# A cheaper norm, masks four pairs ahead at slab ends, and single last loads in a decayed graph sum

## The chip, the cores and the metric

One core of a Trainium2 chip runs the whole kernel. The metric is device time in microseconds (us). The profile shows one execution: TensorE (PE, its weight loads apart as PEld), VectorE (DVE), ScalarE (ACT), GpSimd (POOL), and SyncE (SP), which issues the large loads.

## The reference

```python
N, D_IN, D_OUT, MAX_NEIGH, DECAY = 8192, 64, 64, 100, 0.5
support = x @ weight
mask = (adj != 0)
rank = cumsum(mask, axis=1); deg = rank[:, -1:]
k = minimum(deg, MAX_NEIGH); pos = rank - (deg - k)
w = mask * where(pos > 0, DECAY ** (k - pos), 0)
x = layernorm(x + w @ support + bias)        # over 64 columns, eps 1e-5
```

So every neighbour of a row weighs one half for each neighbour that stands after it. The adjacency is 8192 x 8192 in float32, 268 MB, and each element is used once.

## The kernel before, in words

The rows of the adjacency are split into two chains (`c` = 0, 1) of four slabs; a slab is 1024 rows. Within a slab the neighbours are worked off from the last to the first, in 32 steps. A step takes one pair of blocks of 128 neighbours (HI and LO) in both chains. There are 128 steps `i`, 32 to a slab: steps 32, 64 and 96 begin a slab.

For a pair and a chain, VectorE makes two masks of 128x1024 from the loaded float32 blocks (`compare`, L496 and L498). It then subtracts from the last rows of the HI mask what the earlier steps have counted (`carry`, L516; at a slab's beginning L512). TensorE counts with triangular matrices (L734, L738). ScalarE turns the counts into the bits of the weights 2^-count (`weigh`, L451 for LO, L449 for HI, once each for a chain). TensorE multiplies them with the support into `acc` (L766). A step ends, in this text, when ScalarE has made the second chain's HI weights.

At a slab's end come the neighbours at block borders (`count_left_over`, L751 to L773), `keep_last` (L522), the residual (`add_x`, L598), a turn of the sums by 16 small matmuls a chain (`turn_sums`, L780, with the constants `both_parts`), and the layer norm. The norm's pieces stand on VectorE in the next slab, one behind a step: from step 4 of it for chain 0 and from step 9 for chain 1 (`NORM_FIRST`). GpSimd raises the variance to the power -1/2 (`invert`, L399), stores the result, and saves one row of each mask by a small DMA (L415). The last slab's norm follows the last step.

The adjacency comes through a ring of four tiles of 2 MB. A unit is one load: two pairs of one chain (2 MB), at the start and at the end one pair (1 MB). SyncE issues a load when the masks of the unit that had its place are made (L276). There are seven mask buffers for each chain. `compared_by` says up to which pair the masks are to be made before the carries of a step: with `AHEAD` 4 before step i these are the masks of pair i + 3, with 1 only those of pair i. Before, `AHEAD` is 4 in the first slab, then 3, 2 and 1 in the last. VectorE works strictly in its written order, so a compare that waits for its load holds back the carries behind it.

Before step 0 TensorE makes the support in 8 steps (L816); after `SPREAD_IN` of them it spreads the scales, which VectorE takes.

Of the kernel before, what the change touches and what calls it, by code (L numbers as in the profile page):

```python
def bass_decayed_graph_layernorm(nc, x_columns, adj_blocks, weight, bias, out):
# [42 lines left out]
    AHEAD = [4, 3, 2, 1]  # L44
# [6 lines left out]
    NORM_FIRST = (4, 9)  # L51
# [23 lines left out]
    SPREAD_IN = 6  # L75
# [4 lines left out]
    ADDED, TURNED, STATS, MOMENTS, VAR, CENTRED, SCALED = range(1, 8)  # L80
    NORM = SCALED

    with ExitStack() as ctx:
# [42 lines left out]
        halves = [sb(f"halves{c}", [P, TILES, 6], fp32) for c in CS]  # L126
        moments = [sb(f"moments{c}", [P, TILES, 2], fp32) for c in CS]
# [3 lines left out]
        offset = sb("offset", [P, TILES], fp32)  # L131
# [71 lines left out]
        offset_made = sem("offset_made")  # L203
        scaled_last = sem("scaled_last")
# [25 lines left out]
        units += [(c, i, TWO) for i in range(TWO, STEPS - UNITS, TWO) for c in CS]  # L230
        units += [(c, i, 1) for i in range(STEPS - UNITS, STEPS) for c in CS]
# [5 lines left out]
        def compared_by(i):  # L237
            j = min(STEPS, i + AHEAD[min(i // PAIRS, SLABS - 1)]) - 1
            return max(masks_made.index((j, c)) for c in CS) + 1
# [20 lines left out]
        def after_turn(slab, made):  # L260
            return slab * NORM + made - (slab == SLABS - 1)
# [5 lines left out]
        @block.sync  # L267
        def _(sp):
            def load(u):
                c, i, pairs = units[u]  # L270
                ring, first, loaded, _ = place(u)
                for v in there_before(u):
                    c_before, i_before, pairs_before = units[v]
                    sp.wait_ge(mask_ready[c_before], i_before + pairs_before)
                g, k = divmod(i, TWO)
                sp.dma_start(ring[:, first:first + 2 * pairs, :],  # L276
                             of_groups[c * SLABS * GROUPS + g, :, 2 * k:2 * (k + pairs), :])\
                  .then_inc(loaded, 16)

            def load_left(slab):  # L280
                if slab > 0:
                    sp.wait_ge(turns_made[1], slab)

                for c in CS:
                    for k in range(2):
                        for b, p in ((HI, P - 1), (LO, 0)):
                            sp.dma_start(left_adj[4 * c + 2 * k + b::8, :],
                                         adj_blocks[c * SLABS + slab, :, p, 2 * k + b, :])\
                              .then_inc(left_loaded, 16)

            sp.dma_start(w_twice[0::PARTS, :], weight).then_inc(w_loaded, 16)
            sp.dma_start(x_cols[:, :], x_columns.rearrange("d (h n) -> (d h) n", n=HALF)).then_inc(cols_loaded, 16)
            for u in range(len(units)):
                load(u)
                c, i, pairs = units[u]
                if c == CHAINS - 1 and i % PAIRS == X_LOAD:
                    load_left(i // PAIRS)
            for c in CS:  # L300
                if c == 0:
                    sp.wait_ge(scaled_last, TILES)
                else:
                    sp.wait_ge(norm_steps[c], after_turn(SLABS - 1, SCALED))
                sp.dma_start(out[c * SLABS + SLABS - 1, :, :, :], y[c][:, :, :])\
                  .then_inc(stored_last[c], 16)
            for c in CS:
                sp.wait_ge(stored[c], (SLABS - 1) * 16)
                sp.wait_ge(stored_last[c], 16)

        @block.gpsimd
        def _(pool):
# [112 lines left out]
            for i in range(STEPS):  # L425
# [4 lines left out]
                for c in CS:  # L430
                    if slab > 0 and n == NORM_FIRST[c] + 3:
                        invert(slab - 1, c)
# [6 lines left out]
        def _(act):  # L439
# [39 lines left out]
            act.wait_ge(offset_made, 1)  # L479
            act.wait_ge(stored[0], (SLABS - 1) * 16)  # L480
            for t in range(TILES):
                act.activation(y[0][:, t, :], turned_of(0)[:, t, :], ACT.Identity, bias=offset[:, t:t + 1],
                               scale=inv[0][:, t:t + 1]).then_inc(scaled_last, 1)

        @block.vector
        def _(dve):
# [86 lines left out]

            def scale_residual():
                dve.wait_ge(scales_made, 1)
                dve.tensor_scalar(residual[:, :], parity[:, :], back_scale, None, ALU.mult).then_inc(residual_made, 1)
                dve.tensor_scalar(both_parts[:, :], both_parts[:, :], down_scale, None, ALU.mult)\
# [31 lines left out]
            def find_halves(slab, c, tiles):  # L609
                if slab < SLABS - 1:  # L610
                    dve.wait_ge(norm_steps[c], slab * NORM + TURNED)
                else:
                    dve.wait_ge(turns_made[c], SLABS)
                of = y[c] if slab < SLABS - 1 else turned_of(c)
                for t in tiles:
                    now = dve.bn_stats(halves[c][:, t, :], of[:, t, :])
                if t == TILES - 1:
                    now.then_inc(norm_steps[c], 1)

            def find_moments(slab, c):  # L620
                dve.wait_ge(norm_steps[c], after_turn(slab, STATS))
                for t in range(TILES):
                    now = dve.bn_aggr(moments[c][:, t, :], halves[c][:, t, :])
                now.then_inc(norm_steps[c], 1)
                dve.wait_ge(norm_steps[c], after_turn(slab, MOMENTS))
                dve.tensor_scalar(var[c][:, :], moments[c][:, :, 1], EPS, None, ALU.add)\  # L626
                   .then_inc(norm_steps[c], 1)

            def centre(slab, c):
                dve.wait_ge(norm_steps[c], after_turn(slab, VAR))  # L630
                dve.tensor_tensor(y[c][:, :, :], y[c][:, :, :] if slab < SLABS - 1 else turned_of(c),
                                  moments[c][:, :, 0:1].broadcast_to([P, TILES, D]), ALU.subtract)\
                   .then_inc(norm_steps[c], 1)

            def scale(slab, c):
                dve.wait_ge(norm_steps[c], after_turn(slab, CENTRED))
                dve.wait_ge(inverted[c], slab + 1)
                dve.tensor_tensor(y[c][:, :, :], y[c][:, :, :],
                                  inv[c][:, :].rearrange("p (t a) -> p t a", a=1).broadcast_to([P, TILES, D]),
                                  ALU.mult).then_inc(norm_steps[c], 1)  # L640


            norm = [lambda slab, c: find_halves(slab, c, range(TILES // 2)),
                    lambda slab, c: find_halves(slab, c, range(TILES // 2, TILES)),
                    find_moments, centre, scale]
# [32 lines left out]
            for i in range(3, STEPS):  # L678
# [15 lines left out]
                for c in CS:  # L694
                    if slab > 0 and n == 1:
                        add_x(slab - 1, c)
                    if slab > 0 and 0 <= n - NORM_FIRST[c] < len(norm):
                        norm[n - NORM_FIRST[c]](slab - 1, c)
# [5 lines left out]
            for c in CS:  # L704
                for part in norm[:3]:
                    part(SLABS - 1, c)
            dve.wait_ge(inverted[0], SLABS)
            dve.scalar_tensor_tensor(out=offset[:, :], in0=moments[0][:, :, 0], scalar=-1.0,
                                     in1=inv[0][:, :], op0=ALU.mult, op1=ALU.mult).then_inc(offset_made, 1)
            dve.wait_ge(stored[1], (SLABS - 1) * 16)  # L710
            for part in norm[3:]:
                part(SLABS - 1, 1)
# [169 lines left out]
```

## Time and profile before

| | |
|---|---|
| median of 3 runs | 699.02 us (698.13 to 702.75) |
| the profiled execution | 699.33 us |
| its span | 697.5 us |
| TensorE busy | 618.2 us, 89% |
| VectorE busy | 577.4 us, 83% |
| ScalarE busy | 531.7 us, 76% |
| DMA | 272.66 MB read, 394 GB/s over the span |
| mean granted TensorE clock | 0.978 |

Three engines and the DMA are all nearly full, so shares over the span tell little. What counts is which of them is late in which stretch. A table of stretches with busy time and GB/s tells that; the timelines tell where a step ends.

### The profile page before, as it was taken

How to read it: one execution, taken by the hardware profiler on the slowest of the kernel's cores; microseconds unless marked ns; L12 is line 12 of the kernel's file. 1: busy time of each engine (PE TensorE's matmuls, PEld its weight loads, DVE VectorE, ACT ScalarE, POOL GpSimd, SP SyncE). 2: the span in 40 equal slices, each digit the busy share in tenths (PEclk: the TensorE clock that was granted, in tenths of full speed). 3: DMA queues.
4: the chain of work that ended last, by engine and by line, in shares of the span. 5: the costliest groups of instructions: out<-in, count | busy, mean ns of one | idle time of the engine just before them, and what ended most of it. 6: DMA issues, size and time to landing. Idle time of an engine off the chain costs nothing.

```text
span 697.5 us, 8706 instructions
## 1 busy us (share of the span) xinstructions
PE 618.2 (89%) x2794; PEld 266.2 (38%) x2794; DVE 577.4 (83%) x970; ACT 531.7 (76%) x535; POOL 150.1 (22%) x198
## 2 busy tenths in 40 slices
PE   4698689889899999889899999969989999987994
PEld 4333234333335434333335433323334443433342
DVE  3998997777878999688888899868878899977874
ACT  0687569678787888678787888868777898887893
POOL 5011232112111323112110233211210133211111
PEclk9899899999999999999999999999999999999998
DMA  8999999999999999999999999999999999999950
GB/s 318 432 424 424 427 428 374 414 427 421 429 424 397 383 425 426 359 424 424 426 425 413 396 413 429 390 404 424 427 425 382 374 402 427 425 372 425 417 211 31
DMA packets 25693, 275.87 MB, mean 395 GB/s; under 512 B 6960, under 2 KB 6960, under 8 KB 8368
## 3 DMA queue, kind: packets, MB, share of 16 engines
q1 hardware_dynamic: 20832, 273.18, 95.0%
q0 software_dynamic: 4576, 2.11, 1.1%
q8 instruction: 23, 0.38, 0.2%
q14 instruction: 22, 0.18, 0.1%
q10 hardware_dynamic: 240, 0.02, 0.0%
HBM read 272.66 MB, written 2.10 MB: 394 GB/s over the span
## 4 chain that ended last, share of the span: by engine, by line
DMA 41%; PE 29%; DVE 21%; issue 5%; ACT 2%; DVEq 1%; SPq 0%; ACTq 0%
DMA adj_ring<-in_adj_blocks 40%; PE count L738 11%; PE acc L766 10%; DVE mask L498 7%; DVE mask L516 6%; DVE mask L496 5%; PE count L734 5%; PE acc L780 2%; DMA x_cols<-in_x_columns 1%; ACT wts L451 1%; PE count L816 1%; DVE support L582 1%; ACT wts L449 1%; DVE sums L598 1%; ACT wts_left L456 0%
## 5 line engine op out<-in xcount | busy, mean ns | idle before, releaser
L451 ACT ACTIVATE wts<-count,shift 128x1024 uint16<-128x1024 f32 x256 | 281.3, 1114 | 124.5 <-PE count L738 124.4
L766 PE MATMUL acc<-wts,support 128*128 128x512 bf16 x1024 | 303.3, 383 | 0.2 <-DVE y L606 0.2
L449 ACT ACTIVATE wts<-count 128x1024 uint16<-128x1024 f32 x256 | 248.6, 1020 | 9.2 <-PE count L738 8.6
L496 DVE TENSOR_SCALAR mask<-adj_ring,absent 128x1024 bf16<-128x1024 f32 x256 | 192.7, 753 | 67.0 <-DMA adj_ring<-in_adj_blocks 56.3
L415 POOL DMA_DIRECT2D rows<-mask x128 | 112.3, 877 | 524.4 <-DVE mask L516 497.8
L738 PE MATMUL count<-mask,count_all 128*128 128x512 bf16 x512 | 156.3, 387 | 51.0 <-DVE mask L516 51.0
L498 DVE TENSOR_SCALAR mask<-adj_ring 128x1024 bf16<-128x1024 f32 x256 | 184.5, 721 | 0.0
L516 DVE TENSOR_TENSOR mask<-mask,wts 32x1024 bf16<-32x1024 bf16 x248 | 166.1, 686 | 21.0 <-ACT wts L451 14.9
L734 PE MATMUL count<-mask,count_lo 128*128 128x512 bf16 x512 | 154.9, 385 | 2.9 <-ACT wts L449 2.0
L738 PE MATMUL count<-mask,count_hi 128*128 128x512 bf16 x512 | 155.0, 385 | 1.9 <-ACT wts L451 1.8
L766 PEld LDWEIGHTS acc<-wts,support 128*128 128x128 f16 x1024 | 100.8, 99 | 123.7 <-issue 4.8
L738 PEld LDWEIGHTS count<-mask,count_all 128*128 128x128 bf16 x512 | 46.0, 99 | 127.0 <-DVE mask L516 80.8
L734 PEld LDWEIGHTS count<-mask,count_lo 128*128 128x128 bf16 x512 | 49.4, 98 | 66.8 <-ACT wts L449 20.9
L738 PEld LDWEIGHTS count<-mask,count_hi 128*128 128x128 bf16 x512 | 41.6, 99 | 82.2 <-ACT wts L451 65.1
L399 POOL TENSOR_TENSOR inv<-var,minus_half 128x8 f32<-128x8 f32 x8 | 15.6, 1953 | 12.3 <-DVE var L626 12.2
L780 PE MATMUL acc<-both_parts,sums 128*128 128x64 f32 x128 | 15.4, 274 | 1.2 <-DVE sums L598 1.1
L780 PEld LDWEIGHTS acc<-both_parts,sums 128*128 128x128 f32 x128 | 15.1, 192 | 3.2 <-DVE sums L598 2.6
L816 PE MATMUL count<-w_parts,x_cols 128*128 128x128 f32 x32 | 6.1, 377 | 10.4 <-DMA x_cols<-in_x_columns 10.4
L598 DVE SCALAR_TENSOR_TENSOR sums<-x_cols,residual,acc 128x1024 f32<-128x1024 f32 x8 | 9.9, 1278 | 5.1 <-PE acc L773 5.1
L461 ACT ACT_TABLE_LOAD x1 | 1.3, 1283 | 12.5 <-PE count L816 12.5
L816 PEld LDWEIGHTS count<-w_parts,x_cols 128*128 128x128 f32 x32 | 5.9, 289 | 10.3 <-issue 10.3
L546 DVE TENSOR_REDUCE largest_row<-x_cols 128x1 f32<-128x4096 f32 x1 | 4.4, 4419 | 6.5 <-DMA x_cols<-in_x_columns 6.5
(88 smaller groups left out, 109.6 us busy)
## 6 DMA issues: line engine op xcount, KB each, us to landing
adj_ring<-in_adj_blocks SPq DMA_DIRECT2D x122, 2048.0 KB, 15.4
adj_ring<-in_adj_blocks SPq DMA_DIRECT2D x12, 1024.0 KB, 14.1
x_cols<-in_x_columns SPq DMA_DIRECT2D x1, 2048.0 KB, 8.8
rows<-mask POOLq DMA_DIRECT2D x128, 4.0 KB, 5.9
sums<-in_adj_blocks SPq DMA_DIRECT2D x32, 64.0 KB, 12.6
out<-y POOLq DMA_DIRECT2D x6, 256.0 KB, 8.5
out<-y SPq DMA_DIRECT2D x2, 256.0 KB, 2.2
bias_sb<-in_bias ACTq DMA_DIRECT2D x2, 0.2 KB, 5.5
```

Source lines behind the costliest of these rows:

```text
L415: pool.dma_start(rows[slab % 2][CHAINS * n:CHAINS * (n + 1), :], mask[i % MASKS][P - 1:P, HI, :, :]).then_inc(row_saved[i % MASKS], 16)
L449: act.activation(bits, count[c][:, :], ACT.Relu, scale=float(FIELD)).then_inc(wts_ready[c], 1)
L451: act.activation(bits, count[c][:, :], ACT.Relu, bias=shift[:, 0:1], scale=float(FIELD))\
L496: dve.tensor_scalar(mask[j][:, HI, c, :], ring[:, first + HI, :], 0.0, absent[:, 0:1], ALU.not_equal, ALU.add)
L498: dve.tensor_scalar(mask[j][:, LO, c, :], ring[:, first + LO, :], 0.0, None, ALU.not_equal).then_inc(mask_ready[c], 1)
L516: dve.tensor_tensor(of, of, wts[c][e % WTS][WINDOW, :], ALU.subtract).then_inc(carried[c], 1)
L598: dve.scalar_tensor_tensor(out=sums[c][:, :], in0=x_cols[:, slab * ROWS:(slab + 1) * ROWS], scalar=residual[:, c:c + 1], in1=acc[c][:, :], ...
L734: mm(counts[h], count_lo[:, :], m[:, LO, c, h * BANK:(h + 1) * BANK], start=True, stop=False)
L738: now = mm(counts[h], (count_all if b == LO else count_hi)[:, :], m[:, HI, c, h * BANK:(h + 1) * BANK], start=b == HI, stop=True)
L766: mm(halves_of(acc[c])[h], support[:, place_of(n), b, :, :].rearrange("p d s -> p (d s)"), wts[c][e % WTS][:, h * BANK:(h + 1) * BANK], st ...
L780: now = mm(acc[c][:, t * D:(t + 1) * D], sums[c][:, t * P:(t + 1) * P], both_parts[:, :], start=True, stop=True)
L816: now = mm(prep_bank[s][:, t * P:(t + 1) * P], x_cols[:, column:column + P], w_parts[:, :, :].rearrange("p h d -> p (h d)"), start=True, s ...
```

## The change

The norm no longer uses the statistics instructions. `both_parts` gets 1/64 subtracted before it is scaled, so that the turn gives values with their mean already taken off. VectorE squares them, sums the squares over 64 columns, makes the variance, and scales: pieces at steps 0, 1 and 4 after `NORM_FIRST`. For the last slab ScalarE squares out of PSUM, and VectorE scales both chains. `AHEAD` becomes a table by step: 4 up to 99, 3 from 100, 2 from 108, 1 from 116. The last eight pairs are loaded singly, where it was four. `SPREAD_IN` goes from 6 to 4.

```diff
-    AHEAD = [4, 3, 2, 1]
+    AHEAD = ((0, 4), (100, 3), (108, 2), (116, 1))
+    SINGLE = 8
-    NORM_FIRST = (4, 9)
+    NORM_FIRST, NORM_AT = (4, 9), (0, 1, 4)
-    SPREAD_IN = 6
+    SPREAD_IN = 4
...
-        units += [(c, i, TWO) for i in range(TWO, STEPS - UNITS, TWO) for c in CS]
-        units += [(c, i, 1) for i in range(STEPS - UNITS, STEPS) for c in CS]
+        units += [(c, i, TWO) for i in range(TWO, STEPS - SINGLE, TWO) for c in CS]
+        units += [(c, i, 1) for i in range(STEPS - SINGLE, STEPS) for c in CS]
...
-            j = min(STEPS, i + AHEAD[min(i // PAIRS, SLABS - 1)]) - 1
+            j = min(STEPS, i + [ahead for first, ahead in AHEAD if i >= first][-1]) - 1
...
-                    if slab > 0 and n == NORM_FIRST[c] + 3:
+                    if slab > 0 and n == NORM_FIRST[c] + 2:
                         invert(slab - 1, c)
...
-            act.wait_ge(offset_made, 1)
-            act.wait_ge(stored[0], (SLABS - 1) * 16)
-            for t in range(TILES):
-                act.activation(y[0][:, t, :], turned_of(0)[:, t, :], ACT.Identity, bias=offset[:, t:t + 1],
-                               scale=inv[0][:, t:t + 1]).then_inc(scaled_last, 1)
+            for c in CS:
+                act.wait_ge(turns_made[c], SLABS)
+                act.activation(squares[c][:, :, :], turned_of(c), ACT.Square).then_inc(squared_last[c], 1)
...
-                dve.tensor_scalar(both_parts[:, :], both_parts[:, :], down_scale, None, ALU.mult)\
+                dve.tensor_scalar(both_parts[:, :], both_parts[:, :], 1.0 / D, down_scale, ALU.subtract, ALU.mult)\
...
+            def square(slab, c):
+                dve.wait_ge(norm_steps[c], slab * NORM + TURNED)
+                dve.tensor_tensor(squares[c][:, :, :], y[c][:, :, :], y[c][:, :, :], ALU.mult)\
+                   .then_inc(norm_steps[c], 1)
+
+            def find_var(slab, c):
...
+                dve.tensor_reduce(means[c][:, :], squares[c][:, :, :], AX.X, ALU.add).then_inc(norm_steps[c], 1)
+                dve.wait_ge(norm_steps[c], after_turn(slab, MEANS))
+                dve.tensor_scalar(var[c][:, :], means[c][:, :], 1.0 / D, EPS, ALU.mult, ALU.add)\
                    .then_inc(norm_steps[c], 1)
...
-            norm = [lambda slab, c: find_halves(slab, c, range(TILES // 2)),
-                    lambda slab, c: find_halves(slab, c, range(TILES // 2, TILES)),
-                    find_moments, centre, scale]
+            norm = [square, find_var, scale]
...
             for c in CS:
-                for part in norm[:3]:
-                    part(SLABS - 1, c)
...
+                find_var(SLABS - 1, c)
+            for c in CS:
+                dve.wait_ge(stored[c], (SLABS - 1) * 16)
+                scale(SLABS - 1, c)
```

At the beginning of the last slab VectorE's order was, from the carries of step 95 (`mask4`) on, as follows. `mask5` is pair 96, `mask6` pair 97, `mask0` pair 98; `start` marks the carry of step 96.

```order
L516 TENSOR_TENSOR mask4<-mask4,wts0_2 32x1024
L516 TENSOR_TENSOR mask4<-mask4,wts1_2 32x1024
L512 TENSOR_SCALAR mask5<-mask5,start 32x1024 x2
L522 TENSOR_SCALAR rows0<-wts0_4 32x1024
L522 TENSOR_SCALAR rows0<-wts1_4 32x1024
L496 TENSOR_SCALAR mask6<-adj_ring1,absent 128x1024
L498 TENSOR_SCALAR mask6<-adj_ring1 128x1024
L516 TENSOR_TENSOR mask6<-mask6,wts0_0 32x1024
L496 TENSOR_SCALAR mask0<-adj_ring2,absent 128x1024
L498 TENSOR_SCALAR mask0<-adj_ring2 128x1024
L516 TENSOR_TENSOR mask6<-mask6,wts1_0 32x1024
```

The same place on VectorE now; `mask1` is pair 99, `mask2` pair 100, `mask3` pair 101.

```order
L512 TENSOR_TENSOR mask4<-mask4,wts0_2 32x1024
L512 TENSOR_TENSOR mask4<-mask4,wts1_2 32x1024
L492 TENSOR_SCALAR mask1<-adj_ring3,absent 128x1024
L494 TENSOR_SCALAR mask1<-adj_ring3 128x1024
L508 TENSOR_SCALAR mask5<-mask5,start 32x1024
L492 TENSOR_SCALAR mask2<-adj_ring0,absent 128x1024
L494 TENSOR_SCALAR mask2<-adj_ring0 128x1024
L508 TENSOR_SCALAR mask5<-mask5,start 32x1024
L518 TENSOR_SCALAR rows0<-wts0_4 32x1024
L518 TENSOR_SCALAR rows0<-wts1_4 32x1024
L492 TENSOR_SCALAR mask3<-adj_ring0,absent 128x1024
L494 TENSOR_SCALAR mask3<-adj_ring0 128x1024
```

The compares that stand here are of pairs 99 to 101 and no longer of 97 and 98, and one of them stands ahead of the carry of step 96.

After the last step VectorE had these rows.

```order
L616 BN_STATS halves0<-acc0 128x6 x8
L623 BN_AGGR moments0<-halves0 128x2 x8
L626 TENSOR_SCALAR var0<-moments0 128x8
L616 BN_STATS halves1<-acc1 128x6 x8
L623 BN_AGGR moments1<-halves1 128x2 x8
L626 TENSOR_SCALAR var1<-moments1 128x8
L708 SCALAR_TENSOR_TENSOR offset<-moments0,inv0 128x8
L631 TENSOR_TENSOR y1<-acc1,moments1 128x512
L638 TENSOR_TENSOR y1<-y1,inv1 128x512
```

Now it has these, and ScalarE's two squares stand ahead of them.

```order
L616 TENSOR_REDUCE means0<-squares0 128x8
L618 TENSOR_SCALAR var0<-means0 128x8
L616 TENSOR_REDUCE means1<-squares1 128x8
L618 TENSOR_SCALAR var1<-means1 128x8
L623 TENSOR_TENSOR y0<-acc0,inv0 128x512
L623 TENSOR_TENSOR y1<-acc1,inv1 128x512
```

The statistics of both chains are gone, and chain 0's scaling has moved here from ScalarE.

## Rows read from the trace of the kernel before

**Rows 1.** Waits of SyncE's queue: who, for whom, us, times, longest.

```profile
SPq L276 <- DVE mask L498: 561.2, 118, 8.6
```

**Rows 2.** Stretches: length, busy us and instructions by engine, clock, DMA share, GB/s.

```profile
core 0: us, PE busy (x) PEld busy (x) DVE busy (x) ACT busy (x) POOL busy (x), PEclk, DMA share, GB/s
170.00:200.00 30.00, 27.46 (x124) 11.27 (x123) 24.45 (x39) 24.65 (x26) 5.75 (x7) 1.00 1.01 426
210.00:245.00 35.00, 34.75 (x174) 16.74 (x173) 31.10 (x62) 27.91 (x28) 8.26 (x8) 1.00 0.98 390
...
375.00:410.00 35.00, 34.54 (x165) 15.45 (x164) 31.62 (x63) 28.52 (x29) 8.04 (x8) 1.00 1.00 401
...
530.00:575.00 45.00, 44.50 (x219) 21.09 (x218) 40.97 (x78) 36.67 (x37) 10.64 (x11) 1.00 0.96 380
...
640.00:670.00 30.00, 28.07 (x128) 11.68 (x127) 26.02 (x39) 25.05 (x26) 5.21 (x6) 1.00 1.01 420
```

**Rows 3.** Timeline of VectorE ahead of step 31: start us, us, instruction.

```profile
193.80 0.75 DVE L496 TENSOR_SCALAR mask<-adj_ring,absent 128x1024 bf16<-128x1024 f32 x1 [1.00 <-DMA adj_ring<-in_adj_blocks]
```

**Rows 4.** Timeline of ScalarE: steps 31, 95, 101, 102 and 127.

```profile
198.67 1.93 ACT L449 ACTIVATE wts<-count 128x1024 uint16<-128x1024 f32 x2
...
522.99 1.93 ACT L449 ACTIVATE wts<-count 128x1024 uint16<-128x1024 f32 x2
...
556.32 1.93 ACT L449 ACTIVATE wts<-count 128x1024 uint16<-128x1024 f32 x2
...
560.72 1.93 ACT L449 ACTIVATE wts<-count 128x1024 uint16<-128x1024 f32 x2
...
680.37 1.93 ACT L449 ACTIVATE wts<-count 128x1024 uint16<-128x1024 f32 x2
```

**Rows 5.** Groups by line and shape: count, busy us, mean ns, idle before.

```profile
L496 DVE TENSOR_SCALAR mask<-adj_ring,absent 128x1024 bf16<-128x1024 f32 x256 | 192.7, 753 | 67.0 <-DMA adj_ring<-in_adj_blocks 56.3 <-PE count L738 3.8
L498 DVE TENSOR_SCALAR mask<-adj_ring 128x1024 bf16<-128x1024 f32 x256 | 184.5, 721 | 0.0
...
L616 DVE BATCH_NORM_STATS2 halves<-y 128x6 f32<-128x64 f32 x48 | 7.2, 212 | 0.0
...
L623 DVE BATCH_NORM_AGGREGATE moments<-halves 128x2 f32<-128x6 f32 x64 | 5.1, 155 | 0.1
...
L638 DVE TENSOR_TENSOR y<-y,inv 128x512 f32<-128x512 f32 x7 | 4.8, 687 | 1.0 <-POOL inv L399 1.0
...
L546 DVE TENSOR_REDUCE largest_row<-x_cols 128x1 f32<-128x4096 f32 x1 | 4.4, 4419 | 6.5 <-DMA x_cols<-in_x_columns 6.5
...
L461 ACT ACTIVATE support<-count,scales 128x512 f16<-128x512 f32 x4 | 2.9, 833 | 7.2 <-DVE scales L571 7.2
...
L626 DVE TENSOR_SCALAR var<-moments 128x8 f32<-128x8 f32 x8 | 1.4, 172 | 0.3
```

**Rows 6.** Timeline of VectorE at the third slab end: a carry and the idle before it.

```profile
526.51 0.69 DVE L516 TENSOR_TENSOR mask<-mask,wts 32x1024 bf16<-32x1024 bf16 x1 [1.58 <-ACT wts L451]
```

**Rows 7.** Single loads: chain 1's pairs 98 and 99, and the last of all.

```profile
L276 SPq DMA_DIRECT2D adj_ring<-in_adj_blocks x1: 327/327/327, 511.8 to 511.8; - x1
DMA to landing us min/median/max: 15.1/15.1/15.1
...
L276 SPq DMA_DIRECT2D adj_ring<-in_adj_blocks x1: 432/432/432, 658.0 to 658.0; - x1
...
DMA to landing us min/median/max: 15.3/15.3/15.3
```

**Rows 8.** Timeline of PE in the preparation: the records moved.

```profile
16.25 1.95 PE L816 MATMUL acc<-w_parts,x_cols 128*128 128x128 f32 x16
```

**Rows 9.** Timeline after the last step, all engines.

```profile
685.74 3.79 PE L780 MATMUL acc<-both_parts,sums 128*128 128x64 f32 x32 [0.94 <-DVE sums L598]
...
687.77 1.15 DVE L616 BATCH_NORM_STATS2 halves<-acc 128x6 f32<-128x64 f32 x8 [0.90 <-PE acc L780]
...
689.89 1.66 POOL L399 TENSOR_TENSOR inv<-var,minus_half 128x8 f32<-128x8 f32 x1 [11.97 <-DVE var L626]
...
694.34 0.82 SPq L305 DMA_DIRECT2D out<-y  x2
```

More of the change, by code:

```diff
@@ L78, in bass_decayed_graph_layernorm @@
     LEFT = 2 * PAIRS
-    ADDED, TURNED, STATS, MOMENTS, VAR, CENTRED, SCALED = range(1, 8)
+    ADDED, TURNED, SQUARED, MEANS, VAR, SCALED = range(1, 7)
     NORM = SCALED
@@ L125, in bass_decayed_graph_layernorm @@
         y = [sb(f"y{c}", [P, TILES, D], fp32) for c in CS]
-        halves = [sb(f"halves{c}", [P, TILES, 6], fp32) for c in CS]
-        moments = [sb(f"moments{c}", [P, TILES, 2], fp32) for c in CS]
+        squares = [sb(f"squares{c}", [P, TILES, D], fp32) for c in CS]
+        means = [sb(f"means{c}", [P, TILES], fp32) for c in CS]
         var = [sb(f"var{c}", [P, TILES], fp32) for c in CS]
@@ L202, in bass_decayed_graph_layernorm @@
         inverted = [sem(f"inverted{c}") for c in CS]
-        offset_made = sem("offset_made")
-        scaled_last = sem("scaled_last")
+        squared_last = [sem(f"squared_last{c}") for c in CS]
         stored = [sem(f"stored{c}") for c in CS]
@@ L260, in after_turn @@
         def after_turn(slab, made):
-            return slab * NORM + made - (slab == SLABS - 1)
+            return slab * NORM + made - 2 * (slab == SLABS - 1)
         of_groups = adj_blocks.rearrange("s g p b r -> (s g) p b r")
@@ L300, in _ @@
             for c in CS:
[L301 to L304, printed above, removed]
+                sp.wait_ge(norm_steps[c], after_turn(SLABS - 1, SCALED))
                 sp.dma_start(out[c * SLABS + SLABS - 1, :, :, :], y[c][:, :, :])\
@@ L607, in take_turned @@
                    .then_inc(norm_steps[c], 1)
-            def find_halves(slab, c, tiles):
+            def square(slab, c):
[3 more added lines that the diff above has]
+            def find_var(slab, c):
                 if slab < SLABS - 1:
-                    dve.wait_ge(norm_steps[c], slab * NORM + TURNED)
+                    dve.wait_ge(norm_steps[c], slab * NORM + SQUARED)
@@ L612, in find_halves @@
                 else:
[L613 to L632, printed above, removed]
+                    dve.wait_ge(squared_last[c], 1)
+                dve.tensor_reduce(means[c][:, :], squares[c][:, :, :], AX.X, ALU.add).then_inc(norm_steps[c], 1)
+                dve.wait_ge(norm_steps[c], after_turn(slab, MEANS))
@@ L633, in centre @@
+                dve.tensor_scalar(var[c][:, :], means[c][:, :], 1.0 / D, EPS, ALU.mult, ALU.add)\
                    .then_inc(norm_steps[c], 1)
             def scale(slab, c):
-                dve.wait_ge(norm_steps[c], after_turn(slab, CENTRED))
                 dve.wait_ge(inverted[c], slab + 1)
-                dve.tensor_tensor(y[c][:, :, :], y[c][:, :, :],
+                dve.tensor_tensor(y[c][:, :, :], y[c][:, :, :] if slab < SLABS - 1 else turned_of(c),
                                   inv[c][:, :].rearrange("p (t a) -> p t a", a=1).broadcast_to([P, TILES, D]),
@@ L696, in _ @@
                         add_x(slab - 1, c)
-                    if slab > 0 and 0 <= n - NORM_FIRST[c] < len(norm):
-                        norm[n - NORM_FIRST[c]](slab - 1, c)
+                    if slab > 0 and n - NORM_FIRST[c] in NORM_AT:
+                        norm[NORM_AT.index(n - NORM_FIRST[c])](slab - 1, c)
             for c in CS:
@@ L704, in _ @@
             for c in CS:
-                for part in norm[:3]:
-                    part(SLABS - 1, c)
[L707 to L712, printed above, removed]
+                find_var(SLABS - 1, c)
+            for c in CS:
+                dve.wait_ge(stored[c], (SLABS - 1) * 16)
+                scale(SLABS - 1, c)
         @block.tensor
```

1 line of the change is left out of this document (removed).

## The prediction

> **What bounds the kernel now.** I read the waits of SyncE's queue first, then the table by stretches, the timelines, and the groups by line for prices. The queue that loads the adjacency waits almost only for finished masks [rows 1]: a slot of the ring is refilled when VectorE has compared what lay in it. Where loads lie ready in the queue, 426 GB/s come in and no engine is full (PE 27.5, DVE 24.5, ACT 24.7 us of 30): there the DMA is the bound. At the three slab ends the rate falls to 390, 401 and 380 while PE is all but full (34.75 of 35, 34.54 of 35, 44.50 of 45) [rows 2]: masks come late, loads are issued late, the queue runs shallow. At 426 GB/s these stretches would be shorter by 35 x (1 - 390/426) = 2.96 us, 35 x (1 - 401/426) = 2.05 us and 45 x (1 - 380/426) = 4.86 us.
>
> Two laws follow for when a step ends (the end of ScalarE's second HI weights).
> Tied to DMA: with masks four pairs ahead the carry of step 31 stands behind the compare of pair 34. That compare starts at 193.80, released by its load, the carries follow, and step 31 ends at 198.67 + 1.93 = 200.60: 6.9 us after the landing at 193.7 [rows 3, 4].
> Tied to PE: steps follow at 560.72 - 556.32 = 4.40 us [rows 4], against two loads of 2 MB, 2 x 2.097 MB / 426 GB/s = 9.85 us for two steps, 4.92 each. At a slab's beginning, steps 96 to 101 take 558.25 - 524.92 = 33.33 us, with PE full, for the leftover counts, the turning of the sums and postponed additions.
> From the end of step 95 at 524.92, a third slab tied to PE alone would need 33.33 + 26 x 4.40 = 147.7 us; it took 682.30 - 524.92 = 157.4 us [rows 4]. So 9.7 us of the last slab are waits for masks, with masks only one pair ahead; and 15.2 us of the span of 697.5 us follow step 127.
>
> **The change part by part.**
>
> *Masks four ahead until step 99.* Before, the distance drops by one at each slab end, so that one step makes no masks just there, and every ring slot after it is freed one step, 4.4 us, later. That drop is gone from the first two ends and comes at steps 100, 108 and 116 instead. The dips there held loads back; issued a step earlier they find a queue again. Gain between 0 and 2.96 + 2.05 = 5.0 us; I take 4.5, since PE still falls behind DMA by 33.33 - 6 x 4.92 = 3.8 us at each end, which the queue covers with little over. It costs the compares of one more pair, 2 x (0.753 + 0.721) = 2.9 us of VectorE [rows 5], earlier at the slab end, ahead of carries that PE waits for. VectorE idles there (1.58 us before one carry at the third end [rows 6]), and in the first two slabs the DMA tie hides what is left.
>
> The price is paid in the last slab. Step 95 now stands behind pair 98 and not 96. In before, that load is issued at 511.8 and lands 15.1 us later, at 526.9 [rows 7]; by the DMA law step 95 would end at 526.9 + 6.9 = 533.8, which is 8.9 us later than it did. From there PE is the tie: the masks lie ahead, and each drop of the distance lets a pair's load be 4.9 us later. The 9.7 us of waits go, 8.9 come back as a later start, and I add 0.8 for the carries of step 97, now behind the landing of pair 100. Balance 0.0, between -0.8 (no such delay) and +2.1 (the whole 2.9 shows). So the third dip is no gain of its own: the last slab no longer ends by the DMA. It ends at 533.8 - (gains before pair 98) + 147.7 + 0.8.
>
> *Cheaper norm.* VectorE loses, for each slab and chain, 8 x 0.212 of statistics, 8 x 0.155 of aggregates and the centring, which goes over as many columns as the scale, 0.69: 3.6 us in all. It gains a product over 512 columns (0.69 again) and a sum to 8 values (4.419 us for 4096 columns gives 0.55; I take 0.6) [rows 5]. That is 2.3 us less a chain, 4.6 a slab end. It makes the 4.40 a step good where VectorE has no spare, which the 147.7 already assumes, so it is not counted again; without it the last slab would hold up to 2 us more. The mean goes into the constants of a matmul that runs anyway: 0, bounded by 0.1 either way as its shape is unchanged. The invert moves one step earlier behind a variance that is ready one step earlier: 0; its wait holds back only the saved rows on GpSimd's queue.
>
> *Scales after four preparation steps.* 16 matmul records, 1.95 us [rows 8], go behind the scales. VectorE's first masks and the refill of the first slots come up to that much earlier, but the first loads keep the DMA busy meanwhile: 0 to 1.9, I take 0.5.
>
> *Last eight pairs singly.* 16 loads of 1 MB where there were 4 of 2 MB and 8 of 1 MB. The second pair of a 2 MB load waits a step behind the first; singles take that away when the end is tied to DMA. The last load lands 15.3 us after 657.96, at 673.2 [rows 7], and the end needed 682.3 - 673.2 = 9.1 us where 6.9 do, so 0 to 2.2 us; with the end tied to PE I count 0. Does a smaller load cost rate? In the stretch in which most of the 8 single loads come in the rate is 420 against 426 [rows 2], 0.4 us; 8 more singles cost as much on a DMA that no longer ties the end: 0.
> By the Trainium skill (DMA: Bandwidth & Descriptors, section Bandwidth) a lone 1 MB transfer reaches about 341 GB/s, and transfers should be batched; by its fit of 2 us for each transfer beside the bytes, the four additional ones would add 8 us, an estimate. The trace does not agree for queued loads, 420 GB/s, so it stays out of the sum.
>
> *The tail.* Before: statistics of chain 0 from 687.77, GpSimd's power from 689.89 (1.66 us), stores issued from 694.34, the second 0.4 behind [rows 9]. Now chain 0 squares on ScalarE; the nearest row is 0.833 for 512 columns out of PSUM [rows 5], which I take, with 0.4 to 0.9 as bounds. Then sum 0.6, variance 0.17 [rows 5], power 1.66. Chain 1's sums are turned by 685.74 + 3.79 = 689.53: square to 690.4, sum and variance to 691.25, power after chain 0's to 693.0, the scale, store at 693.8 instead of 694.73. Gain 0.9, between 0.4 and 1.3.
>
> Sum: 4.5 + 0.5 + 0.0 + 0.9 = 5.9 us. The span goes from 697.5 to 691.6; the profiled execution took 699.33, 1.8 more than its span and 0.3 more than the median of 699.02. So 693.4 by the execution, 693.1 by the median: **693.2**. Within 1%, 692.0 to 706.0, is what a measurement here can hardly tell from no change.
>
> **The rivals.**
>
> *Three drops starve the last slab.* Each drop of the distance holds loads back one step, and there are three now, at 100, 108 and 116. Without the old losses the last load would land at 673.2 - 0.5 - 4.5 - 4.86 = 663.3, and the end is the landing + 6.9 = 670.2 plus s for each drop, against PE's 533.8 - 5.0 + 147.7 + 0.8 = 677.3. PE stays the tie while s < 2.4. The dips of before, each with one drop, cost 2.05 to 4.86. At s = 3 step 127 ends at 679.2 and the time is 695.3; from s = 4.3 the kernel is slower than before, and at 4.86 step 127 ends at 684.8: 684.8 + 15.2 - 0.9 + 1.8 = 700.9. For it: the first drop falls into the third slab end. Against it: the later two fall where PE is full but has no extra work. Chance 0.25, of it 0.08 slower than before.
>
> *Four ahead is not reached at the ends*, because VectorE waits for a mask buffer (seven) still being counted. Then there is no early issue and no later start; what stays is the tail, the head and half of what singles can give, 0.9 + 0.5 + 1.1: 696.8. Against it: the first slab runs four ahead already. Chance 0.12.
>
> *PE's floor is lower than its rows.* Then the DMA ties the end: 670.2 plus 3 x 0.5, tail as above: 671.7 + 15.2 - 0.9 + 1.8 = 687.8. It would need steps under 4.40, of which no row tells. Chance 0.06.
>
> *Single loads run at the rate of a shallow queue.* If the 16 single loads came at the 380 GB/s of the third dip, their 16.8 MB would take 44.2 us and not 39.4, 4.8 more; with s = 2 the end is 676.2 + 4.8 = 681.0: 697.1. Against it: the 420 above. Chance 0.04.
> The Trainium skill's rule on batching, cited above, points this way.
>
> **How the numbers follow.** The forecast has 0.53; its own range is 690.5 to 696, from the bounds of the terms. Below 690 lies the low-floor rival and little else, above 698.5 the starving drops at over 4 us: low 690, high 698.5. Faster by over 1% takes four tenths of the forecast and the low floor: 0.28. Slower by over 1% would need more than the dearest rival: 0.03. The same: 0.69.
>
> **What would show it.** Right: about 426 GB/s at the first two slab ends; steps at 4.40 from step 102 on with PE full to the end; step 95 about 7 us after the landing of pair 98; step 127 near 677, 5 us earlier, and more than 7 us after the last landing; the end 14 us after it. Wrong: dips of old size at the first two ends; waits for the adjacency load at VectorE in the last 20 steps; a rate under 410 in the last 30 us of loading; waits of masks for counts.

## The result, and the profile after

| | before | after |
|---|---|---|
| median | 699.87 us (698.13 to 702.75, 22 runs) | 698.06 us (696.98 to 700.35, 22 runs) |
| span of the profiled execution | 697.5 us | 696.4 us |
| step 95 ends | 524.92 | 533.03 |
| last load lands | 673.2 | 674.4 |
| step 127 ends | 682.30 | 682.57 |
| span left after step 127 | 15.2 | 13.8 |

The ratio is 0.9974, with a 95% interval of 0.9965 to 0.9983: the time falls by 0.26%, where 0.8% was forecast. In the profiles step 127 ends 0.3 us later than before and the rest of the span is 1.4 shorter, so what arrived is the shorter tail.

The same stretches as in [rows 2], and one more (240 to 260) that an experiment needs; the columns are those of [rows 2].

```profile
170.00:200.00 30.00, 27.39 (x124) 11.18 (x122) 25.21 (x39) 24.59 (x26) 5.65 (x6) 1.00 1.01 425
210.00:245.00 35.00, 34.50 (x172) 16.42 (x172) 31.30 (x48) 27.55 (x28) 7.94 (x8) 1.00 1.01 426
240.00:260.00 20.00, 19.35 (x89) 8.07 (x87) 18.88 (x30) 17.65 (x18) 5.16 (x7) 1.00 1.01 423
375.00:410.00 35.00, 34.50 (x174) 16.66 (x173) 31.34 (x47) 27.50 (x27) 7.31 (x7) 1.00 1.00 400
530.00:575.00 45.00, 42.37 (x207) 19.46 (x204) 36.72 (x56) 35.14 (x36) 8.68 (x10) 1.00 0.92 372
640.00:670.00 30.00, 30.00 (x138) 12.75 (x137) 28.05 (x42) 27.34 (x29) 5.24 (x6) 1.00 1.02 420
```

The dip at the first slab end is gone, 426 where it was 390; at the second nothing changed, 400 where it was 401; at the third the rate is lower, 372 where it was 380. From 640 us on PE is full, as the forecast has it.

ScalarE's second HI weights, which end steps 95, 101 and 127, answer to [rows 4].

```profile
531.10 1.93 ACT L447 ACTIVATE wts<-count 128x1024 uint16<-128x1024 f32 x2
...
566.09 1.93 ACT L447 ACTIVATE wts<-count 128x1024 uint16<-128x1024 f32 x2
...
680.64 1.93 ACT L447 ACTIVATE wts<-count 128x1024 uint16<-128x1024 f32 x2
```

Steps 96 to 101 took 34.99 us, steps 102 to 127 (682.57 - 568.02) / 26 = 4.41 each.

The load of pair 98, chain 1, and the last one, answer to [rows 7].

```profile
L277 SPq DMA_DIRECT2D adj_ring<-in_adj_blocks x1: 328/328/328, 510.7 to 510.7; - x1
...
DMA to landing us min/median/max: 15.4/15.4/15.4
...
L277 SPq DMA_DIRECT2D adj_ring<-in_adj_blocks x1: 328/328/328, 657.6 to 657.6; - x1
...
DMA to landing us min/median/max: 16.9/16.9/16.9
```

Pair 98 lands at 510.7 + 15.4 = 526.1, and 526.9 before [rows 7]. This is the number that decides: the forecast had it 5 us earlier, and it came 0.8 earlier.

The timeline of the tail answers to [rows 9].

```profile
686.01 3.79 PE L759 MATMUL acc<-both_parts,sums 128*128 128x64 f32 x32 [0.94 <-DVE sums L595]
688.04 0.60 ACT L479 ACTIVATE squares<-acc 128x512 f32<-128x512 f32 x1 [4.07 <-PE acc L759]
688.68 0.69 DVE L616 TENSOR_REDUCE means<-squares 128x8 f32<-128x512 f32 x1 [1.53 <-ACT squares L479]
...
689.65 3.42 POOL L397 TENSOR_TENSOR inv<-var,minus_half 128x8 f32<-128x8 f32 x2 [11.37 <-DVE var L618]
...
692.14 2.09 SPq L303 DMA_DIRECT2D out<-y  x2
693.17 0.69 DVE L623 TENSOR_TENSOR y<-acc,inv 128x512 f32<-128x512 f32 x1 [1.06 <-POOL inv L397]
```

The square takes 0.60 us, the sum to eight values 0.69; GpSimd's two powers, 3.42 us together, hold up the second scaling.

The groups by line for the new norm within the slabs answer to those of [rows 5].

```profile
L616 DVE TENSOR_REDUCE means<-squares 128x8 f32<-128x512 f32 x8 | 5.4, 680 | 2.4 <-ACT squares L479 2.4
L623 DVE TENSOR_TENSOR y<-y,inv 128x512 f32<-128x512 f32 x6 | 4.1, 686 | 0.0
L608 DVE TENSOR_TENSOR squares<-y 128x512 f32<-128x512 f32 x6 | 4.1, 684 | 0.0
```

A chain's norm costs VectorE 0.68 + 0.68 + 0.17 + 0.69 us, about what was forecast (0.69, 0.6, 0.17, 0.69).

### The profile page after: what moved, and what is told of

The parts are those of the page before. It is cut to its first block, busy times and chain, and to the rows that moved or that the text cites. A ratio compares the mean times of both kernels' runs of the same rounds, so it can differ in the third digit from the quotient of the medians.

```text
span 696.4 us, 8576 instructions
## 1 busy us (share of the span) xinstructions
PE 609.4 (88%) x2794; PEld 262.7 (38%) x2794; DVE 570.5 (82%) x849; ACT 530.5 (76%) x529; POOL 149.5 (21%) x198
## 4 chain that ended last, share of the span: by engine, by line
DMA 39%; PE 35%; DVE 19%; issue 5%; ACT 1%; DVEq 1%; POOLq 0%; POOL 0%; SPq 0%
DMA adj_ring<-in_adj_blocks 37%; PE acc L745 14%; PE count L717 13%; DVE mask L494 7%; PE count L713 6%; DVE mask L512 6%; DVE mask L492 4%; DMA x_cols<-in_x_columns 1%; PE acc L759 1%; PE count L795 1%; DVE sums L595 1%; DVE support L579 1%; ACT wts L449 1%; DVEq L491 0%; DVE y L603 0%
## 5 line engine op out<-in xcount | busy, mean ns | idle before, releaser
L717 PE MATMUL count<-mask,count_all 128*128 128x512 bf16 x512 | 154.2, 383 | 58.8 <-DVE mask L512 58.8
L713 PE MATMUL count<-mask,count_lo 128*128 128x512 bf16 x512 | 153.3, 381 | 3.5 <-ACT wts L447 2.0
L759 PE MATMUL acc<-both_parts,sums 128*128 128x64 f32 x128 | 15.4, 275 | 0.9 <-DVE sums L595 0.9
```

Of the source, the lines that this page charges most:

```text
L713: mm(counts[h], count_lo[:, :], m[:, LO, c, h * BANK:(h + 1) * BANK], start=True, stop=False)
L717: now = mm(counts[h], (count_all if b == LO else count_hi)[:, :], m[:, HI, c, h * BANK:(h + 1) * BANK], start=b == HI, stop=True)
L759: now = mm(acc[c][:, t * D:(t + 1) * D], sums[c][:, t * P:(t + 1) * P], both_parts[:, :], start=True, stop=True)
```

## The experiments

Two theories stood against each other. The **rate theory** is the prediction's: bytes that do not move in a dip are lost, and a dip that is filled brings every later landing forward by its length. The **landing-floor theory** (in the first runs' expectations: slowest-engine theory) says: a load has landed only when the slowest of the 16 DMA engines has done its share. The others run ahead into the loads that lie queued, so a dip only takes back what they had run ahead. As long as the slowest has work, the landings keep their pace of 4.9 us for 2 MB.

All ratios are to the kernel before, with their 95% interval. Step ends and landings are from one profile of each kernel; where no chain is named, a landing is that of chain 1's load.

**The table alone** (kernel before, with only this).

```diff
-    AHEAD = [4, 3, 2, 1]
+    AHEAD = ((0, 4), (100, 3), (108, 2), (116, 1))
```

> The kernel before with the new table of distances alone (4 until step 99, then 3, 2, 1). Rate theory (the prediction's: a dip in GB/s at a slab end is loading time lost): pair 98 lands 4 to 5 us earlier than before and the time falls by about 4 us. Slowest-engine theory (a load has landed when the slowest of the 16 DMA engines has done its share; a dip only idles the others): pair 98 lands within 1 us of before, step 95 ends at that landing + 6.9, some 8 us later than before, and the last slab runs at PE's pace from there; the time is within 1 us of before or up to 2 us over it, since the dearer norm stays.

Measured: 700.02 us, 1.0003 (0.9990 to 1.0015). The stretches of the three slab ends:

```profile
210.00:245.00 35.00, 34.50 (x170) 16.10 (x170) 31.51 (x63) 27.53 (x28) 7.47 (x8) 1.00 1.01 426
375.00:410.00 35.00, 34.50 (x173) 16.63 (x172) 31.55 (x62) 27.73 (x27) 7.25 (x7) 1.00 1.00 402
530.00:575.00 45.00, 43.33 (x211) 20.09 (x211) 38.34 (x72) 35.74 (x35) 8.34 (x9) 1.00 0.92 368
```

The first dip is filled and the time has not moved. Pair 98 lands at 524.9, 2.0 earlier, which lies between the 1 of the one theory and the 4 to 5 of the other. Step 95 ends at 531.8, step 127 at 682.7.

**All but the table** (the changed kernel with the old distances).

```diff
-    AHEAD = ((0, 4), (100, 3), (108, 2), (116, 1))
+    AHEAD = ((0, 4), (32, 3), (64, 2), (96, 1))
```

> The changed kernel with the old distances (4, 3, 2, 1 by slab). Rate theory: the dips of before return at all three slab ends and the time is about 5 us over the changed kernel's. Slowest-engine theory: the dips return too, but the last load lands at about 673 all the same; step 95 ends near 525 again, the end is tied to the last load, which with single loads leaves 6.9 us to the end of step 127 and not 9.1: about 680, and with the new tail 3 to 4 us under before, 1.5 to 2 us under the changed kernel.

Measured: 696.28 us, 0.9945 (0.9928 to 0.9962); once more, later:

> The changed kernel with masks ahead as before (4, 3, 2, 1 by slab) once more, beside the two kernels before it on the same chip: 696 to 697 by its first measurement of 0.9945 of the kernel before.

Measured: 696.87 us, 0.9955 (0.9942 to 0.9969). The stretches of the first of the two:

```profile
210.00:245.00 35.00, 34.75 (x174) 16.89 (x174) 30.65 (x48) 27.95 (x28) 8.19 (x8) 1.00 0.99 394
375.00:410.00 35.00, 34.96 (x165) 15.67 (x165) 31.34 (x49) 29.18 (x29) 9.22 (x9) 1.00 1.00 404
530.00:575.00 45.00, 44.71 (x221) 21.36 (x219) 40.50 (x61) 36.62 (x36) 10.29 (x11) 1.00 0.98 396
```

And the load of pair 98, with the ScalarE row that ends step 95:

```profile
L277 SPq DMA_DIRECT2D adj_ring<-in_adj_blocks x1: 328/328/328, 510.9 to 510.9; - x1
...
DMA to landing us min/median/max: 15.0/15.0/15.0
...
520.92 1.93 ACT L447 ACTIVATE wts<-count 128x1024 uint16<-128x1024 f32 x2
```

The dip at the first end is back, 394, and pair 98 lands at 525.9, no later than the 526.1 with the dip filled (526.7 in the later run). Step 95 no longer stands behind that pair: it ends at 522.9, 10 us earlier, and the last slab ends tied to the DMA, step 127 7.8 us after the last landing (672.6). In the later run it is 8.1. There TensorE, busy only 3.50 of the 5 us before, had a mean granted clock of 0.66 from 635 to 640 us, so for part of them the lower of its two levels (1.2 GHz), and step 118 ended 8.5 us after the landing of pair 118 (633.2) and not 6.9. This version beats the kernel before in both runs. It beats the changed kernel (0.9965 to 0.9983) clearly in the first; in the second the intervals just touch.

**Three ahead from step 80.**

```diff
+    AHEAD = ((0, 4), (80, 3), (108, 2), (116, 1))
```

> The changed kernel with distance 3 from step 80 on, then 2 from 108 and 1 from 116 as it has them: the third slab end is met with masks three ahead. Slowest-engine theory: step 95 ends at the landing of pair 97 + 11.3, some 5 us earlier than in the changed kernel, and the end is tied by the last load's landing + 6.9 to 8: 2 to 3 us under the changed kernel. Rate theory: the third dip deepens to its old size, 1 to 2 us more of loading are lost, and the time is that of the changed kernel or over it.

Measured: 697.05 us, 0.9953 (0.9938 to 0.9967). Pair 98 lands at 526.4, step 95 ends at 526.9 and step 127 at 680.5, 7.8 after the last landing. By the ratios this is 1.5 us under the changed kernel, where the landing-floor theory had 2 to 3 and the rate theory nothing; it cannot be told from the run with the old distances.

**More code to load.** 2016 tiny memsets on GpSimd, in mid-slab, change no result.

```diff
+                if 16 <= n < 30:
+                    ...
+                    for k in range(36):
+                        now = pool.memset(ones_f[:, k:k + 1], 1.0)
```

> The changed kernel with 2016 more instructions on GpSimd, each a write of one column that nobody reads: 36 behind each of 14 steps in the middle of every slab. Some 16 more packets of code of 8 KB are loaded, each about 0.31 us on one DMA engine. Slowest-engine theory, with the code on the DMA engine that is the slowest: pair 98 lands 2 to 4 us later and the time rises by 2 to 5 us. Slowest-engine theory with the code elsewhere, and rate theory: within 0.5 us of the changed kernel.

Measured: 698.97 us, 0.9985 (0.9970 to 1.0000). The queue that fetches code moved 37 packets where it had 21, and the last load landed 1.1 us later. Pair 98 landed at 526.3, 0.2 later, where 2 to 4 had been expected if the code went to the slowest engine. An effect of that size is not there; a smaller one stays open.

**Light additions.**

```diff
+                wide = BANK if b == LO and n == 0 else BANK // 2
                 for h in of:
-                    mm(halves_of(acc[c])[h], ..., wts[c][e % WTS][:, h * BANK:(h + 1) * BANK],
+                    mm(halves_of(acc[c])[h][:, 0:wide], ..., wts[c][e % WTS][:, h * BANK:h * BANK + wide],
```

> The changed kernel, with TensorE's additions into acc cut to half their columns (256 of 512 in each half bank) except at a slab's first step; half of the weighted sums are so left out. TensorE is then never late, at slab ends or in the last slab, and VectorE has about 4.3 us of work in a step. If the loads land at a pace of the DMA's own, whatever the masks do (landing-floor theory), pair 98 lands at 525 to 526 and the last load at 671 to 674, as in all kernels so far; the end is that landing plus 7.8 plus a tail of 13.8: a span of 693 to 695, a time of 695 to 697. If slow stretches at the slab ends and in the last slab are lost landing time (rate theory, that of the prediction), all 2.96 + 2.05 + 4.86 = 9.9 us of them come back: the last load lands near 664, span 685, time 687.

Measured: 695.52 us, 0.9931 (0.9918 to 0.9944). The last load's row:

```profile
L277 SPq DMA_DIRECT2D adj_ring<-in_adj_blocks x1: 327/327/327, 653.0 to 653.0; - x1
...
DMA to landing us min/median/max: 18.3/18.3/18.3
```

With half of the weighted sums left out, PE is busy only 25.3 of the 30 us from 640, and still the last load lands at 671.3, not at 664. The landing is where the floor theory had it. The run does not show what a kernel without dips does, since the third end still dips (374).

**Norm, tail and scales alone**, and **singles alone** (the first on the changed kernel with the old distances, the second on the kernel before).

```diff
-    SINGLE = 8
+    SINGLE = 4
```

> The changed kernel with masks ahead as before (4, 3, 2, 1 by slab) and the last four pairs singly as before; so the new norm, tail and scales alone. Landing-floor theory: the last load lands near 673 as in the kernel before, step 127 ends 9.1 us after it, the tail is 13.8 and not 15.2: 1.4 us less than before, about 698.6 to 699 here, where the same kernel with eight pairs singly took 696.28. If the new norm itself made VectorE lighter where it ties the slab ends, step 95 and the last landing come earlier by 2 us or more and the time is under 697.

Measured: 697.75 us, 0.9964 (0.9951 to 0.9977). The last load lands at 674.0, step 127 ends 9.1 later, the tail is 13.8, all as the floor theory had it. But the time is 2.6 us less by medians (1.6 to 3.4 by the interval), where the tail explains 1.4, and neither expectation (698.6 to 699, or under 697) fits. What gives the other 0.2 to 2.0 us is not known.

```diff
-        units += [(c, i, TWO) for i in range(TWO, STEPS - UNITS, TWO) for c in CS]
-        units += [(c, i, 1) for i in range(STEPS - UNITS, STEPS) for c in CS]
+        units += [(c, i, TWO) for i in range(TWO, STEPS - SINGLE, TWO) for c in CS]
+        units += [(c, i, 1) for i in range(STEPS - SINGLE, STEPS) for c in CS]
```

> The kernel before with only the number of pairs loaded singly at the end changed, from four to eight. Landing-floor theory: the last load lands at 672.5 to 673.5 as in all kernels, and step 127 ends 7.8 us after it and not 9.1: 1.3 us faster than before, about 699.0 here. If singles cost rate, the last landing is later by 1 us or more and nothing is gained.

Measured: 699.71 us, 0.9993 (0.9977 to 1.0009). Step 127 does end 7.8 us after the last landing, but that landing is at 675.5 in this profile, and pair 98, long before the singles, is already 1.8 later than before (528.7). Inconclusive: the landings of one kernel scatter as much as the gain.

**Left-over loads on GpSimd's queue** (distances as before).

```diff
-                if c == CHAINS - 1 and i % PAIRS == X_LOAD:
-                    load_left(i // PAIRS)
...
                 save_row(i)
+                if n == X_LOAD:
+                    load_left(slab)
```

> The changed kernel with masks ahead as before (4, 3, 2, 1 by slab), and the eight small loads of the left-over blocks of each slab issued on GpSimd's queue at step 20 of the slab and not in SyncE's queue between the large loads. The large load next to them takes 6.7, 6.7, 7.2 and 6.9 us to land after the one before it, where 4.9 is the pace: 7.9 us in all. If that is because they stand in one queue with the large loads, up to 7.9 of it comes back and the time is 689 to 694. If it is the work of the DMA engines on their packets (0.5 MB a slab, 1.2 us at 426 GB/s, or more since they are small), it stays: 695.5 to 697. Slower, if GpSimd's issue holds up the saved rows.

Measured: 698.54 us, 0.9971 (0.9959 to 0.9983), above both expectations, where these loads on SyncE gave 0.9945. The last landing is only 0.8 earlier (671.9), and step 127 as well (679.6), so most of the cost stayed. What made the profiled execution longer came behind step 127, 16.8 us of span for 13.8; from the waits of SyncE's queue:

```profile
SPq L86 <- PEq L86: 3.1, 1, 3.1
```

At the last barrier SyncE waits 3.1 us for PE's sequencer, 0.2 in the changed kernel. Why is not known, and the tail scatters: in the later run with the old distances it is 15.2, with a wait of 0.2. By the Trainium skill (DMA: Bandwidth & Descriptors, section Issuing engines are not separate DMA queues) transfers of all issuers interleave on the same 16 engines; the small gain in landing agrees.

**Holds.** The loads of pairs 12, 48 and 80 of chain 0 are issued late, in mid-slab.

```diff
+    HOLDS = ((12, 1, 10), (48, 0, 47), (80, 0, 80))
...
+                for at, by, upto in HOLDS:
+                    if (c, i) == (0, at):
+                        sp.wait_ge(mask_ready[by], upto)
```

> The changed kernel, with three single holds in SyncE's queue, each in the middle of a slab where the loads are the bound: the load of pair 12 (chain 0) waits until the next unit's masks are made too (about 4.9 us later than it would be issued), that of pair 48 until the first mask of the unit after that (about 7), that of pair 80 until that unit's second mask (about 10, when hardly anything is left in the queue). Rate theory: the bytes that do not move during a hold are lost time, so the landings behind each hold shift by the dip that the stretch shows in GB/s. Landing-floor theory: a dip while the slowest DMA engine still has packets costs no landing: the first hold shows a lower rate for its stretch, but pair 28 lands within 0.5 us of the 164.4 of all other kernels; the second shifts landings by less than its dip; only the third, which empties the queue, shifts all later landings by its full dip of some 2 us or more, which the end shows.

Measured: 699.38 us, 0.9986 (0.9976 to 0.9996). The first hold made no dip at all: issued 4.8 us late, pair 12 (chain 0) landed at 75.5 in both kernels, and pair 28 at 164.3. The stretches of the other two:

```profile
240.00:260.00 20.00, 19.41 (x89) 8.03 (x87) 18.83 (x30) 17.72 (x19) 5.23 (x7) 1.00 0.90 363
...
410.00:430.00 20.00, 18.70 (x85) 7.60 (x82) 17.33 (x28) 17.20 (x17) 6.48 (x6) 1.00 0.79 312
```

And the held load of pair 48 (chain 0), and that of pair 80 of chain 1, which is issued right behind the held one:

```profile
L281 SPq DMA_DIRECT2D adj_ring<-in_adj_blocks x1: 328/328/328, 252.3 to 252.3; - x1
...
DMA to landing us min/median/max: 7.8/7.8/7.8
...
L281 SPq DMA_DIRECT2D adj_ring<-in_adj_blocks x1: 432/432/432, 421.1 to 421.1; - x1
...
DMA to landing us min/median/max: 13.4/13.4/13.4
```

The changed kernel without holds, the same two loads:

```profile
L277 SPq DMA_DIRECT2D adj_ring<-in_adj_blocks x1: 328/328/328, 245.3 to 245.3; - x1
...
DMA to landing us min/median/max: 14.7/14.7/14.7
...
L277 SPq DMA_DIRECT2D adj_ring<-in_adj_blocks x1: 328/328/328, 416.2 to 416.2; - x1
...
DMA to landing us min/median/max: 15.0/15.0/15.0
```

Pair 48 is issued 7.0 us later and lands at 252.3 + 7.8 = 260.1, against 245.3 + 14.7 = 260.0. Its stretch moved 363 GB/s against 423, which is 20 x (1 - 363/423) = 2.8 us of bytes, and the landing lost 0.1. Only when the queue ran empty (DMA share 0.79, 312 against 427, 5.4 us of bytes) did landings move: 434.5 against 431.2, 3.3 us. Of that only 0.8 was left at pair 92 (497.5 against 496.7) and 1.2 at the last load (675.6 against 674.4), where the floor theory had the full shift to the end. A dip with work left in the queue cost this landing almost nothing; the rate theory falls.

The traces also show how. A load's semaphore is counted up 16 times, and the load has landed with the last count. Without the hold the counts of pair 48 came from 254.80 to 259.96 us, with it from 259.16 to 260.05. The hold made the first count 4.4 us later and the last 0.1: it took back what the early shares were ahead. At the first slab end it is the same. With the old distances the load of pair 42 (chain 0) was issued 4.8 us later than in the changed kernel (220.3 for 215.5); its counts came from 227.14 to 229.30, and in the changed kernel from 225.26 to 229.24.

Filling the first dip is still worth something. Pair 48 of chain 0 lands at 259.4 to 260.1 in the six profiles with that dip filled (the holds left out), and at 260.8 to 261.7 in the seven with the dip. That is 1.2 us on the mean, and not 2.96; by pair 60 the two groups overlap (324.6 to 325.7, and 325.1 to 326.4).

**No drop at the third slab end, or at any.**

```diff
+    AHEAD = ((0, 4), (32, 3), (64, 2), (120, 1))
```

> The changed kernel with masks ahead as before up to step 95 (4, 3, 2), but 2 kept until step 119 and 1 from 120, so with no drop at the third slab end. Landing-floor theory: last landing 671.4 (that with light additions) to 672.6, the end tied to it by 7.8: 695 to 696.5, as with the drop. Rate theory: the third dip of 4.86 us is gone and, as step 95 still stands behind pair 96 only, TensorE does not tie: 692.

Measured: 700.30 us, 1.0004 (0.9991 to 1.0017). The stretch of the third slab end:

```profile
530.00:575.00 45.00, 44.49 (x219) 20.97 (x218) 41.15 (x62) 36.65 (x36) 10.31 (x11) 1.00 1.01 426
```

Its load of pair 118, and the ScalarE rows that end steps 117 and 127:

```profile
L277 SPq DMA_DIRECT2D adj_ring<-in_adj_blocks x1: 333/333/333, 611.4 to 611.4; - x1
...
DMA to landing us min/median/max: 21.4/21.4/21.4
...
637.77 1.93 ACT L447 ACTIVATE wts<-count 128x1024 uint16<-128x1024 f32 x2
...
681.80 1.93 ACT L447 ACTIVATE wts<-count 128x1024 uint16<-128x1024 f32 x2
```

```diff
+    AHEAD = ((0, 4), (72, 3), (80, 2), (120, 1))
```

> The changed kernel with masks four ahead until step 71, 3 until 79, 2 until 119, then 1: no drop at any slab end. Landing-floor theory: as the run before, 695 to 696.5, as four ahead at the first two ends gives no landing. Rate theory: 690 or less, as all three dips are gone and step 95 stands behind pair 96.

Measured: 700.11 us, 1.0003 (0.9989 to 1.0018).

Both theories missed the time. The landing was as the floor theory says: the third dip is filled, 426 for 380 [rows 2], and the last load still lands at 672.8 (673.5 in the second). But I had the end 7.8 us behind it, and it is 10.9 in both. With two ahead, step 117 stands behind the landing of pair 118 (632.8) and ends 6.9 us after it, at 639.7, as the DMA law has it; the ten steps left run at PE's pace and take 44.0 us, to 683.7. In the second kernel it is 633.4, 640.3 and 684.4. With one ahead it is step 118 that stands behind that pair: in the first run with the old distances it ended at 639.5, 6.9 after 632.6, and the nine steps left need 39.6 us, to 679.1, which is 1.3 before the end that the last load set there (680.4). So the step of distance cost 4.4 us less those 1.3, the 3.1 by which I was off.

## Why the prediction was wrong, step by step

**The step that failed** is the first term of the sum, "I take 4.5": that the dips of 2.96 and 2.05 us at the first two slab ends are lost time which comes back when they are filled, so that pair 98 lands, and step 95 ends, 5.0 us earlier with the head's 0.5. Measured: 0.8 us. I worked out the dip from GB/s, which counts bytes of all loads in flight, and used it as a shift of landings. The table alone filled the first dip and gained no time; with the dip back the landing stayed; the hold took 2.8 us of bytes out and moved the landing 0.1. The counts show why: a dip delays the early counts of a load and hardly the last. By the Trainium skill (DMA: Bandwidth & Descriptors, section Why a DMA increments its semaphore by 16 and not by 1) a transfer's engines finish independently and it has landed when all have; the trace agrees, with 5.2 us between the first and the last count of pair 48. Whether it is always the same engine that comes last, and why it lags, the traces do not show.

The size of the miss: step 127 was forecast at 677.3 and ended at 682.6, 5.3 later. Of these 4.2 are the landing (step 95 at 533.0, not 528.8). The rest is 34.99 us for steps 96 to 101, where I had 33.33 + 0.8, 0.9, and 0.2 in the 26 steps.

**The second dip** was not even filled (400 and 402), which I had not foreseen. Loads issued late are not its cause: pair 74 of chain 0 was issued 13.1 us ahead of its landing in the changed kernel and 9.7 before, and landed at 394.9 and 395.2. What makes that rate stays open.

**The DMA law and the price of the distance** held: step 95 ends 533.0 - 526.1 = 6.9 us after the landing of pair 98, so it stands 8.1 us later than before, the 8.9 of the forecast less the 0.8 by which the landing came earlier. The only return for it is the 9.7 us of waits in the last slab, and with steps 96 to 101 longer by 1.7 (0.8 was allowed) the balance is even: 682.6 against 682.3. With the old distances the new tail and the singles show in full, and the time is lower by 0.0019 to 0.0029 of it, 1.3 to 2.0 us.

**The PE law** held: 4.41 a step from 102 on, PE full, and the end 8.2 us after the last landing. It holds by little: the last load alone would have set the end at 674.4 + 7.8 = 682.2. In the runs with more code and with holds, which have the same masks, the last landing (675.5 and 675.6) did set it, 7.8 us behind.

**The tail** gave 1.4 instead of 0.9, a little over its upper bound of 1.3. ScalarE's squares took 0.60 and not 0.83, twice in the chain; the sums to eight values took 0.69 and not 0.6.

**Singles** cost no rate: in the stretch from 640 the rate is 420, as before, and they land 2.5 us apart. The 8 us that the forecast named and left out come from a fit which the Trainium skill (DMA: Bandwidth & Descriptors) has in its section Anatomy of one DMA, for loads that GpSimd issues; these are SyncE's, and no run here bears the 8 us out. Tied to PE they gained nothing, as forecast; where the end is tied to the DMA they bring step 127 from 9.1 to 7.8 us behind the last landing. The norm was costed at nothing within the slabs; what it gives there stays open, as the run with norm, tail and scales alone gained 0.2 to 2.0 us more than its tail. The head's 0.5 did not arrive: pair 28 lands at 164.5, before at 164.2.

**The rivals.** Single loads at a shallow queue's rate, and a lower PE floor, are refuted by the rows above. "Four ahead is not reached" fails at the first end. "Three drops starve the last slab" saw something real, 372 GB/s with the DMA idle for 8% of that stretch, and between pairs 98 and 118 the landings took 108.7 us (109.4 with the table alone, 105.7 with light additions, 106.6 before); and there the early shares' lead was used up: the counts of pair 102 came over 7.6 us, those of pair 108 (chain 0) over 0.8. But the end was tied to PE, by 0.4 us, so that is not what set it.

## What to carry to other kernels

Take the pace of a stream from its landings, load by load, and not from GB/s: a dip in the rate costs time only if landings move. Before filling a dip, hold one load back in a stretch without one, with as much left in the queue: what the landings then lose tells what filling can bring. Running further ahead is no free reserve: the last step stands behind a later landing, and steps that are only half a microsecond faster than the loads need some 9 of them for each step of distance (4.92 / (4.92 - 4.40), an estimate from this kernel's paces).

## What the runs showed of the hardware

A load issued 7.0 us late landed 0.1 late while others lay in the queue; the first of its 16 counts came 4.4 us later. In all fourteen profiles pair 28, ahead of every dip, landed between 164.1 and 165.3 us, pair 60 between 329.6 and 331.3, and pair 98 between 524.8 and 528.7, whatever the masks did. The same kernel's spans scatter by 2.7 us (693.4 to 696.1, six runs), which is more than most of these edits move.
